# Last expert layer in slots of 128 rows, with each slot's input weights copied to a fixed place

**Profile.** The page is one execution under the profiler, slowest core; times in us unless marked ns, Lnnn a source line. Parts: engine busy times, 40 slices in busy tenths (PEclk is TensorE's granted clock), DMA queues, the critical chain, the costliest instruction groups (busy, mean ns, idle before and its releaser), DMA issues.

```text
span 819.5 us, 16876 instructions
## 1 busy us (share of the span) xinstructions
PE 610.7 (75%) x5984; PEld 539.1 (66%) x5984; DVE 544.0 (66%) x975; ACT 378.6 (46%) x568; POOL 434.1 (53%) x406
## 2 busy tenths in 40 slices
PE   5957889999996416779544553079999999999960
PEld 4646888889985315567432443068898889888850
DVE  3963689999988675668446776945555555555527
ACT  2644267777765315555314666324344443333420
POOL 6663668988886137767328863453333333332120
PEclk9986699999998757889985776579999999999995
DMA  8201002211222426776742322021111111111018
GB/s 277 78 3 28 26 2 66 66 50 50 66 66 65 118 72 180 220 217 166 219 137 82 98 78 79 5 78 42 50 46 48 53 53 54 48 47 39 21 38 303
DMA packets 35824, 70.27 MB, mean 86 GB/s; under 512 B 5985, under 2 KB 22114, under 8 KB 35490
## 3 DMA queue, kind: packets, MB, share of 16 engines
q1 hardware_dynamic: 25442, 42.70, 16.8%
q0 software_dynamic: 8160, 22.29, 9.8%
q10 hardware_dynamic: 2144, 4.19, 1.4%
HBM read 50.81 MB, written 18.35 MB: 84 GB/s over the span
## 4 chain that ended last, share of the span: by engine, by line
PE 48%; DVE 21%; issue 8%; POOL 8%; DMA 7%; ACT 7%; SPq 0%; POOLq 0%; ACTq 0%; DVEq 0%
PE banks L1202 45%; DMA slot_region<-normed_rows,index 4%; PE banks L1400 2%; POOL wb_region L568 2%; POOL slot_region L536 1%; DVE x_res L1129 1%; DVE w_region L895 1%; DVE rs L887 1%; DVE w_region L900 1%; ACT w_region L675 1%; POOL w_region L452 1%; DMA w_region<-token_y 1%; DVE w_region L1034 1%; DVE slot_region L1034 1%; POOL rv L476 1%
## 5 line engine op out<-in xcount | busy, mean ns | idle before, releaser
L1202 PE MATMUL banks<-w_region 128*128 128x128 f16 (+5 forms) x1948 | 174.9, 251 | 31.9 <-POOL w_region L527 12.1
L1202 PEld LDWEIGHTS banks<-w_region 128*128 128x128 f16 (+1 forms) x1948 | 160.7, 126 | 41.4 <-POOL w_region L527 12.4
L1202 PE MATMUL banks<-w_region,wb_region 128*128 (+1 forms) x1168 | 137.9, 277 | 11.8 <-DMA wb_region<-wk 6.6
L1202 PEld LDWEIGHTS banks<-w_region,wb_region 128*128 128x128 f16 (+1 forms) x1168 | 119.2, 105 | 26.0 <-issue 7.9
L578 POOL DMA_INDIRECT token_y<-slot_region,lg x46 | 45.4, 987 | 157.6 <-DVE slot_region L1099 150.6
L737 ACT ACTIVATE wb_region<-wb_region 128x1024 f32<-128x1024 f32 x46 | 48.6, 1057 | 166.7 <-DVE wb_region L1081 166.7
L1202 PE MATMUL banks<-slot_region,w_region 128*128 128x256 f16 x1104 | 125.3, 274 | 0.0
L1202 PEld LDWEIGHTS banks<-slot_region,w_region 128*128 x1104 | 107.6, 98 | 12.6
L536 POOL DMA_INDIRECT slot_region<-normed_rows,index x92 | 91.9, 999 | 36.2 <-issue 23.8
L1081 DVE SCALAR_TENSOR_TENSOR wb_region<-banks,b_s 128x1024 f32<-128x1024 f32 x46 | 56.2, 1224 | 70.0 <-PE banks L1202 70.0
L1090 DVE TENSOR_TENSOR wb_region<-wb_region 128x1024 f16<-128x1024 f32 x46 | 56.2, 1221 | 25.7 <-ACT wb_region L741 25.7
(11 more groups left out here) (237 smaller groups left out, 1077.2 us busy)
## 6 DMA issues: line engine op xcount, KB each, us to landing
staging<-w_t SPq DMA_DIRECT2D x24, 512.0 KB, 4.2
sorted_y<-slot_region SPq DMA_DIRECT2D x23, 256.0 KB, 4.7
w_region<-w_t SPq DMA_DIRECT2D x8, 512.0 KB, 5.5
x_res<-x SPq DMA_DIRECT2D x4, 512.0 KB, 9.7
staging<-w_in SPq DMA_DIRECT2D x4, 512.0 KB, 3.7
normed_rows<-w_region SPq DMA_DIRECT2D x16, 128.0 KB, 1.7
staging<-w_out SPq DMA_DIRECT2D x4, 512.0 KB, 3.7
normed_rows<-wb_region SPq DMA_DIRECT2D x16, 128.0 KB, 2.0
```

What stands on the lines that cost most here:

```text
L1202: return t.matmul(o, a, b, start=start, stop=stop)
```

**Timings so far.**

- median of 3 runs: 822.01 us (821.63 to 823.38)
- profiled execution, its own time: 821.37 us
- its span, first to last instruction: 819.5 us
- TensorE busy over the span: 610.7 us (75%)
- VectorE / ScalarE / GpSimd busy over the span: 544.0 / 378.6 / 434.1 us
- last expert layer, 540 to 787 us: TensorE busy: 246.04 of 247.00 us, granted clock 1.00
- the same stretch: VectorE / ScalarE / GpSimd busy: 138.78 / 97.17 / 80.60 us
- one scatter on GpSimd in this layer: 987 ns

**Computes.**

```python
def _L1_ffn_ref(x, router_w, router_b, w1, b1, w2, b2):   # x: layer-normed; 2048 tokens, D 256, H 1024, E 8, K 2
    logits = x_flat @ router_w.T + router_b
    probs = jax.nn.softmax(logits, axis=-1)
    topk_prob, topk_idx = jax.lax.top_k(probs, K)
    y = jnp.zeros_like(x_flat)
    for e in range(E):
        gate = jnp.sum(jnp.where(topk_idx == e, topk_prob, 0.0), axis=-1)
        h = jax.nn.gelu(x_flat @ w1[e].T + b1[e])
        out = h @ w2[e].T + b2[e]
        y = y + gate[:, None] * out
    return y.reshape(Bx, Sx, Dx)
```

**Patch.** The last layer gets its own slot size, 128 rows in place of 256, and 39 slots in place of 23 (46 half slots). A half slot's hidden values fit one PSUM region, so slot_up, bias, GELU and low part are no longer split. Before each slot VectorE copies the expert's input weights (two float16 copies of 128 x 2,048, one for each half of the hidden size) to w_slot, a fixed place in SBUF, and slot_up reads them there, without a register in the address; slot_down still uses the register. VectorE's order in a step becomes: columns of slot s+1, the two weight copies of slot s+1 (each once slot_up of s has read that half), bias of s, output of s-3, low part of s-1. TensorE runs slot_down one slot later than before (LAG 2). The gather runs four slots ahead in a ring of eight. The first expert layer keeps slots of 256; its semaphores are shared with the last one's.

```diff
-    A = 2
-    SW = A * P
-    NSLOT = (2 * T + E * (SW - 1)) // SW
-    NQ = A * NSLOT
+    TILES = (2, 1)
+    NSLOTS = [(2 * T + E * (a * P - 1)) // (a * P) for a in TILES]
+    NQS = [a * n for a, n in zip(TILES, NSLOTS)]
+    LAG = 2
...
-            m.LAG = 3 - m.PARTS
+            m.RING, m.AHEAD, m.YB = ((3, 2, 3), (8, 4, 4))[layer]
...
+        w_slot = STG[:, :, :].rearrange("p a b -> p (a b)").bitcast(F16).rearrange("p (s n) -> p s n", n=H1)
...
+            def slot_weights(j, a):
+
+                m = moes[1]
+                if j >= 1:
+                    dve.wait_ge(sem("half_up"), 2 * (j - 1) + a + 1)
+                half = slice(a * m.H // 2, (a + 1) * m.H // 2)
+                src = m.wa[:, bass.ds(expert_of[j] * (2 * DC * m.H), 2 * DC * m.H)].rearrange("p (s n) -> p s n", n=m.H)
+                v.tensor_copy(w_slot[:, :, half], src[:, :, half]).then_inc(sem("slot_weights"), 1)
...
+            def slots_of_last():
...
+                n = NSLOTS[1]
+                for s in range(-1, n + LAG + 1):
+                    if s + 1 < n:
+                        slot_cols(1, s + 1)
+                        expert_at(s + 1)
+                        for a in range(2):
+                            slot_weights(s + 1, a)
+                    if 0 <= s < n:
+                        slot_bias(1, s)
+                    if 0 <= s - LAG - 1 < n:
+                        slot_out(1, s - LAG - 1)
+                    if 0 <= s - 1 < n:
+                        slot_lo(1, s - 1)
...
+            def slot_up_last(j):
+
+                m = moes[1]
+                pe.wait_ge(sem("slot_cols"), made(1, j + 1))
+                if j >= 2:
+                    pe.wait_ge(sem("h_biased"), made(1, j - 1))
+                xT, ps = m.xT[:, j % 2], hidden(m, j)
+                for a in range(2):
+                    pe.wait_ge(sem("slot_weights"), 2 * j + a + 1)
+                    for hc in range(a * m.HC // 2, (a + 1) * m.HC // 2):
+                        w = slice(hc * P, (hc + 1) * P)
+                        for dc in range(DC):
+                            last = three(ps[:, hc, :], w_slot[:, dc, w], w_slot[:, DC + dc, w],
+                                         xT[:, dc, :], xT[:, DC + dc, :], dc == 0, dc == DC - 1)
+                    last.then_inc(sem("half_up"), 1)
```

More of the change, by code:

```diff
@@ L85, in build @@
     VW_STEP = 4
-    AHEAD = 2
-    RING = 3
-    YB = 3
     with ExitStack() as ctx:
@@ L177, in build @@
         rv = sb("rv", [P, 4, 2, 2], F32)
-        mxs = sb("mxs", [P, NH], F32)
-        rq = sb("rq", [P, 2, NH], F32)
-        rs = sb("rs", [P, NH], F32)
+        heads = sb("heads", [P, max(4 * NH, 2 * max(NSLOTS))], F32)
+        mxs = heads[:, 0:NH]
+        rq = heads[:, NH:3 * NH].rearrange("p (b h) -> p b h", b=2)
+        rs = heads[:, 3 * NH:4 * NH]
         lg = sb("lg", [P, NT, E], F32)
@@ L244, in build @@
             m.H, m.HC, m.wa, m.wb, m.b = H, H // P, wa, wb, b_s
-            m.PARTS = A if layer else 1
-            m.HH = m.HC // m.PARTS
-            m.LAG = 3 - m.PARTS
-            m.rows, at = carve(SLR, 0, [RING, A, 2 * D], F16)
-            m.xT, at = carve(SLR, at, [2, 2 * DC, SW], F16)
-            m.y, at = carve(SLR, at, [YB, A, D], F32)
+            m.A, m.NSLOT, m.NQ = TILES[layer], NSLOTS[layer], NQS[layer]
+            m.SW = m.A * P
+            m.RING, m.AHEAD, m.YB = ((3, 2, 3), (8, 4, 4))[layer]
+            m.rows, at = carve(SLR, 0, [m.RING, m.A, 2 * D], F16)
+            m.xT, at = carve(SLR, at, [2, 2 * DC, m.SW], F16)
+            m.y, at = carve(SLR, at, [m.YB, m.A, D], F32)
             if layer == 0:
-                m.g, at = carve(W1R, 65536 - 8192, [2, m.HH, SW], F32)
-                m.hh, at = carve(W1R, at, [2, m.HC, SW], F16)
-                m.hl, at = carve(W1R, at, [2, m.HC, SW], F16)
+                m.g, at = carve(W1R, 65536 - 8192, [2, m.HC, m.SW], F32)
+                m.hh, at = carve(W1R, at, [2, m.HC, m.SW], F16)
+                m.hl, at = carve(W1R, at, [2, m.HC, m.SW], F16)
                 m.b2, _ = carve(W2R, 65536 - 8192, [E * D], F32)
             else:
-                m.hh, at = carve(WBR, 0, [2, m.HC, SW], F16)
-                m.hl, at = carve(WBR, at, [2, m.HC, SW], F16)
-                m.g, at = carve(WBR, at, [2, m.HH, SW], F32)
+                m.hh, at = carve(WBR, 0, [2, m.HC, m.SW], F16)
+                m.hl, at = carve(WBR, at, [2, m.HC, m.SW], F16)
+                m.g, at = carve(WBR, at, [2, m.HC, m.SW], F32)
                 assert at <= 24576
@@ L290, in build, with slot_columns, slot_banks, hidden @@
         LAST = slice(FULL * 6, NH)
[L293 to L304, removed]
+        def slot_columns(m, j):
+            return bank[7 * (j % 2)].bitcast(F16)[:, 0:2 * DC * m.SW].rearrange("p (c t) -> p c t", t=m.SW)
+        def slot_banks(m, j):
+            b = 5 if m.A == 2 else 5 + j % 2
+            return PSUM[:, b:b + m.A, 0:D]
+        def hidden(m, j):
+            b = 1 + 2 * (j % 2)
+            return PSUM[:, b:b + 2, :].rearrange("p b (c t) -> p (b c) t", t=m.SW)[:, 0:m.HC, :]
+        def made(layer, n):
+            return layer * NSLOTS[0] + n
+        def up_done(layer, n):
+            return (sem("half_up"), 2 * n) if layer else (sem("slot_h"), n)
+        def gathered(layer, j):
+            k = j % moes[layer].RING
+            first = TILES[0] * len(range(k, NSLOTS[0], moes[0].RING)) if layer and k < moes[0].RING else 0
+            return sem(f"rows_gathered{k}"), 16 * (first + TILES[layer] * (j // moes[layer].RING + 1))
         block = ctx.enter_context(nc.Block())
@@ L375, in _, with keep_y @@
                 stage(PRE + 2 + i)
[L377 to L381, removed]
+            yv = y_dram.rearrange("(j a p) d -> j p a d", a=TILES[0], p=P)
+            def keep_y(j):
+                sp.wait_ge(sem("y_ready"), j + 1)
+                sp.dma_start(yv[j], moes[0].y[:, j % moes[0].YB]).then_inc(sem(f"y_kept0_{j % moes[0].YB}"), 16)
             for k in RINGED[0:2]:
@@ L387, in _ @@
             load(moes[0].b2, b_out0.partition_broadcast(P), "b2_loaded0")
-            for j in range(NSLOT + 4):
+            for j in range(NSLOTS[0] + 4):
                 if RINGED.start + 2 + j < RINGED.stop:
@@ L522, in number_tokens @@
             def number_tokens(layer):
+                NQ = NQS[layer]
                 at_q = routes[layer][:, 128:128 + NT * NQ].bitcast(F16).rearrange("p (n q) -> p n q", q=NQ)
@@ L531, in gather_rows @@
                 m = moes[layer]
[L532 to L535, removed]
+                for a in range(m.A):
+                    if j >= m.RING:
+                        pool.wait_ge(sem("slot_tr"), made(layer, j - m.RING + 1))
+                    q = m.A * j + a
                     g.indirect_dma_start(
-                        out=m.rows[:, j % RING, a, :], out_offset=None, in_=rows_dram,
+                        out=m.rows[:, j % m.RING, a, :], out_offset=None, in_=rows_dram,
                         in_offset=bass.IndirectOffsetOnAxis(ap=index[:, q:q + 1], axis=0)).then_inc(
-                        sem(f"rows_gathered{layer}_{j % RING}"), 16)
+                        gathered(layer, j)[0], 16)
             def slot_rows(layer):
@@ L545, in slot_rows @@
                     pool.wait_ge(sem(f"rows_kept{1 + 2 * layer}_{b}"), 16 * (NT // 2))
-                for j in range(AHEAD):
+                m = moes[layer]
+                for j in range(m.AHEAD):
                     gather_rows(layer, j)
@@ L549, in slot_rows @@
                     pool.wait_ge(sem("back_ready"), 1)
-                for j in range(NSLOT + 3 * layer):
-                    if j + AHEAD < NSLOT:
-                        gather_rows(layer, j + AHEAD)
+                for j in range(m.NSLOT + 3 * layer):
+                    if j + m.AHEAD < m.NSLOT:
+                        gather_rows(layer, j + m.AHEAD)
                     if layer == 1 and j >= 3:
@@ L559, in slot_rows @@
                 if layer == 0:
-                    for b in range(YB):
-                        pool.wait_ge(sem(f"y_kept0_{b}"), 16 * len(range(b, NSLOT, YB)))
+                    for b in range(m.YB):
+                        pool.wait_ge(sem(f"y_kept0_{b}"), 16 * len(range(b, m.NSLOT, m.YB)))
             def gather_y(layer, i, ring):
@@ L573, in scatter_y @@
             def scatter_y(j):
[L575 to L580, removed]
+                m = moes[1]
+                pool.wait_ge(sem("y_ready"), made(1, j + 1))
+                g.indirect_dma_start(
+                    out=y_token, out_offset=bass.IndirectOffsetOnAxis(ap=back[:, j:j + 1], axis=0),
+                    in_=m.y[:, j % m.YB, 0, :], in_offset=None).then_inc(sem(f"y_kept1_{j % m.YB}"), 16)
             slot_rows(0)
-            g.iota(behind, pattern=[[P, NQ]], base=2 * (T + 1), channel_multiplier=1,
+            g.iota(behind, pattern=[[P, NQS[1]]], base=2 * (T + 1), channel_multiplier=1,
```

(179 more changed lines are left out.)

21 lines of the change are left out of this document (12 added, 9 removed).

**Forecast.** TensorE was taken to bound the last layer, with VectorE close: 39 slots at 5.65 us make 220 us against 251, 31 saved, plus about 1 us for one scatter less; likeliest 790 us, range 783 to 808 us.

**Effect.** Faster: a run takes 5.1% less time than it did.

The changed kernel takes 779.66 us (median of 4 runs, 779.22 to 782.7) against 822.11 us before: a ratio of 0.9494, 95% interval 0.9463 to 0.9525, so 42 us less. The span of the profiled execution falls from 819.5 to 777.6 us, by 41.9 us. The predicted time was 790 us, the range 783 to 808 us: the direction was right, the range 3 us too high.

A forecast was written before the change was run, and what follows sets the result against it.

The forecast's parts named there:

- TensorE sets the pace of the layer: Last layer: TensorE's matmuls follow one another without a gap, 10.93 us per slot of 256 rows, 251 us for 23 slots.
- TensorE's sum: Last layer, 39 slots of 128 rows: slot_up 2.7 us, slot_down 2.62, transposes 0.22; 5.55 us a slot, 216 us, 35 less.
- The pace for narrow matmuls, 56 ns: Slot_up's 48 half-width matmuls take 56 ns each, the pace of the transposes (0.45 us for 8), so 2.7 us.
- the allowance for VectorE: Last layer: VectorE needs about 5.7 or 4.5 us a slot by copy pace; period taken as 5.65 us, 220 us, 31 saved.
- weight copies of 1.2 us: VectorE copies 2,048 elements at the PSUM copy's pace, about 1.2 us each, and needs about 5.7 us a slot.
- copies twice as fast: If copies between SBUF places go twice as fast, VectorE needs about 4.5 us a slot and TensorE stays the limit.
- something between: 5.65 us a slot: Last layer's period, expected between the cases of slow and fast VectorE copies: 5.65 us a slot, 220 us, 31 saved.
- The end: End of the last layer: one scatter less saves about 1 us more.
- The strongest way to the other side: Weight copies take about 2.3 us each; VectorE needs 7.9 us a slot, 308 us; kernel about 879 us; chance of slower 0.07.

**Why the kernel became faster by more than was predicted.**

The main cause of the gain is that TensorE computes 39 tiles of 128 rows in place of 46. Slots of 128 rows leave less padding at the end of each expert, and TensorE, without a gap in this layer before and after, needs about the same for a tile: 5.47 us before, 5.52 us after. This was shown by giving the changed kernel 46 slots: it then took 823.08 us, 0.9998 of the time before (0.997 to 1.0026), against 779.66 us and 0.9494 with 39.

The copies to a fixed place gain nothing of their own but make the narrow slots possible. Without them, with the expert's offset in a register of the address, the kernel took 839.55 us (ratio 1.0184), as the 48 matmuls of slot_up took 4.30 us in place of 2.68. With fixed addresses in the same region of SBUF, no copies, and the choice of the expert left out, it took 781.87 us, so it is the register and not the place. The program has 32 instructions that compute these addresses in registers for the 48 matmuls, and they add 1.62 us. Three narrow matmuls with their two register instructions take 4.30 / 16 = 0.27 us; three of twice the width, in slot_down of the changed kernel, take 2.62 / 8 = 0.33 us, also with two register instructions. In the kernel before, the program has two for every three wide matmuls of slot_up and one (of another kind) for every three of slot_down, and both take 5.24 us for 48. So the wide matmuls seem to hide them; no run took the register out of wide matmuls.

The prediction, point by point:

- That TensorE sets the pace of the layer was right: 160.00 of 160 us busy before and after.
- TensorE's sum was right: 5.55 us a slot and 35 us saved were predicted, 5.52 us and 34.9 us measured. The pace for narrow matmuls, 56 ns, was read from the transposes and held for slot_up. The prediction did not ask whether it holds with a register in the address; it does not (4.30 us in place of 2.68), and the change had taken the register out. So far the term was right by luck and not by argument.
- The step that failed is the allowance for VectorE. With weight copies of 1.2 us the prediction added up 5.7 us of VectorE's work a slot, with copies twice as fast 4.5 us, and took "something between: 5.65 us a slot" as the period, which gave back 4 of the 35 us. A copy took 0.70 us, VectorE was busy 4.31 us a slot (125.01 of 160 us, times 5.52), and the period stayed TensorE's. The fault goes deeper than the price: with copies slowed to 1.23 us, about the price that the prediction took, by making each a maximum of the weights with themselves, VectorE was busy 97% of the time, the period still 5.52 us and the time 781.24 us. Its work then came to 5.38 us a slot and not 5.7, because an instruction starts before the recorded end of the one ahead of it: in the changed kernel the durations of VectorE's groups add up to 134.4 us, where it was busy 125.01. So neither price made VectorE the limit, and an amount in between had no ground. What the slower copies did cost, about 2 us from the last routing to the end (278.5 us against 276.6), lies at the start of the layer, where TensorE has no slot_down yet to cover them.
- Without this allowance the sum would have given 786 us, inside the range and 6 us above what was measured. Those 6 us are the start of the layer (2.0), the end (0.7 more than predicted), the routing (0.5) and 2.8 us of scatter.
- The Trainium skill's page "VectorE: DVE Perf Modes", section "Side-by-side: where the cycles go for N=2048 bf16", gives about 693 ns for 2,048 elements at four a cycle and about 1,224 ns at two; the trace agrees with 697 ns for the copy and 1,225 ns for the maximum.
- The start of the layer had no term and gave 2.0 us: TensorE transposes the first two slots ahead of the first slot_up, so two gathers, eight transposes and one copy stand there in place of four gathers and sixteen transposes. The end gave 1.7 us where 1 was predicted, and the routing 0.5 us.
- 2.8 us of the span's difference lie ahead of the last routing, in layers whose work is the same. They are not a gain: in the seven profiles of this study, all with the same work ahead, that routing began anywhere from 495.75 to 505.80 us. From its start to the end of the span the change saved 39.1 us (315.7 to 276.6). With a scatter of 10 us there, a range that ended 7 us below the likeliest time was too narrow on the side where all the omitted terms lay.
- The strongest way to the other side, copies at 2.3 us each that make VectorE the limit, did not come: 0.70 us each.

**What to carry to other kernels.**

Where one engine is busy without a gap, count its work items first: smaller slots pay by the padding that they no longer compute, if an item costs the same. Before making matmuls narrower, look whether they have a register in the address: here three narrow ones took 0.27 us with their two register instructions and 0.17 us without, and copying the weights to a fixed place, by an engine with time to spare, paid. And add up a hidden engine's work from start to start and not from durations, and leave it out of the period until it exceeds the limiting engine's.

**What the runs showed of the hardware that was not expected.**

GpSimd's issue of a scatter took 987 ns before and takes 1.7 us now. The timeline of all engines, the kernel after:

```profile
641.45 1.21 DVE L1110 TENSOR_TENSOR wb_region<-wb_region 128x1024 f16<-128x1024 f32 x1
...
641.81 1.72 POOL L594 DMA_INDIRECT token_y<-slot_region,lg  x1 [2.24 <-DVE slot_region L1118]
...
643.55 0.69 DVE L1094 COPY staging<-w_region 128x2048 f16 x1 [0.56 <-PE banks L1240]
643.83 1.26 POOL L552 DMA_INDIRECT slot_region<-normed_rows,index  x1 [0.30 <-issue]
...
750.58 0.97 POOL L594 DMA_INDIRECT token_y<-slot_region,lg  x1 [0.76 <-DVE slot_region L1118]
```

GpSimd's timeline in the kernel without the copies:

```profile
645.65 1.72 POOL L594 DMA_INDIRECT token_y<-slot_region,lg  x1 [4.15 <-DVE slot_region L1118]
647.67 0.97 POOL L552 DMA_INDIRECT slot_region<-normed_rows,index  x1 [0.30 <-issue]
```

The gathers, 560 to 720 us, with each copy replaced by a maximum (a tensor_tensor with two inputs in SBUF):

```profile
L552 POOL DMA_INDIRECT slot_region<-normed_rows,index x29 | 36.7, 1265 | 8.8 <-issue 8.8
```

The scatter starts while VectorE subtracts two operands in SBUF (L1110) and is 0.7 us longer, with copies and without. The gather is 0.3 us longer where a weight copy, or the maximum in its place, overlaps it, and 0.97 us long without. At the end of the layer, with VectorE idle, the scatter takes 0.97 us again (the last row of the first timeline). GpSimd has time to spare here (86.20 of 160 us busy), so it cost nothing. The Trainium skill's page "SBUF — State Buffer", section "Who interferes with whom", says that a VectorE copy that uses two ports, or a VectorE instruction with two SBUF inputs against a GpSimd instruction that reads SBUF, and GpSimd hold each other up; these durations agree for the gather, where the run without the copies took the overlap away (0.97 us); no run took away the scatter's overlap with the subtraction. The same section infers that a tensor_tensor does not hold up the making of a DMA's descriptors; the gather's 1.27 us beside the maximum, against 0.97 us without, does not fit that.
